# A gated recurrence on eight cores: a scan on VectorE for the state's low part, copies in halves, outputs on GpSimd

## The chip, the cores and the metric

The kernel runs on one Trainium2 chip with 8 cores. Each core takes 16 of the 128 sequences and works alone. The time is device microseconds of the slowest core.

## What is computed

For each of 128 sequences of T = 64 positions with 256 features, a gated recurrence runs over the positions (E = 256), and its states are added to x. The weights are 256x256; v stands for the sequence's condition times C plus a bias, computed once.

```python
def step(h, xs):
    xzt, xrt, xht = xs
    z = sigmoid(xzt + h @ U_z + vz)
    r = sigmoid(xrt + h @ U_r + vr)
    hh = tanh(xht + r * h @ U + vh)
    h_new = (1.0 - z) * h + z * hh
    return h_new, h_new
out = x + scan(step, h0=0)
```

## The kernel before, in words

**Layout.** Features lie on 128 partitions in NC = 2 halves, the B = 16 sequences of a core beside them, so a state is 128x32. TensorE holds the weights and takes 16 columns per half. Everything that a step adds before its sigmoid or tanh lies in PSUM: six banks `pre[parity][g]` (g is R, Z or H), each with the sums of a chunk of CHUNK = 16 positions. ScalarE seeds a bank with v (`seed`, L468 to L476), TensorE adds the products of x for the chunk (`project`, L336), 36 products of 256 columns per chunk, spread as `FILLERS` (L262) over the 15 steps before it, and then in each step the products of the state.

**High and low parts.** For exactness each operand is a high part and a low part: U as two f16 tensors (u_hi, u_lo), W and x in another format (w_hi, w_lo, x_hi, x_lo), the state h as h_hi and h_lo (f16), r*h as rh_hi and rh_lo. A product is hi*hi + lo*hi + hi*lo. States carry a factor STATE = 4096; `back` scales on ScalarE take scales out again.

**The guess.** The high parts needn't be exact; the low part makes up the rest. So a step first makes a guess of r and of hh from high parts alone (`times_u_guess`, L328, into the second halves of r_ps and hh_ps), and with it rh_hi and h_hi early: h_hi = s + z*hh_guess. TensorE multiplies these while the exact hh and r are being made; only the low parts wait for them. `seed_guess` (L478) copies the sums of four positions (GROUP) into the guess's place.

**One step t**, engine by engine:

- TensorE (L426 to L453): waits for rh_hi: guess of hh, u_hi and u_lo of H times rh_hi, one product of x, waits for rh_lo: its four matmuls (`hh_summed`), the other one or two products of x. Waits for h_hi: guess of r, u_hi and u_lo of R, u_hi of Z for step t+1; waits for h_lo: R times h_lo (`r_summed`), then u_lo of Z and Z times h_lo (`z_summed`). Each such group is four matmuls (2 halves in, 2 out). Most use the "framed" operands, 16 columns with 32 zeros beside them (`times_u_framed`, L320).
- ScalarE (L519 to L562): r, keep = 1 - z (a sigmoid with a negative scale), z, hh_guess, in two of four steps a guess's seed, hh, then in some steps one large copy (SEED_STEPS, X_HI_STEP: 128x512), r_guess.
- VectorE (L645 to L695), all of them `combine` (a scalar_tensor_tensor, recorded as L629) on 128x32: rh = r*h, rh_lo, s = keep*h, q_guess = z*hh_guess, h_hi = s + q_guess, hi_less_s, then q = z*hh, h_lo = q - hi_less_s, h_new = s + q, and rh_hi = r_guess*h_hi. In steps 1, 2, 4 and 5 of a chunk it makes a quarter of the next chunk's x_lo (L687), and every fourth step four positions of the output y = h/4096 + x (`result`, L640; L695).
- GpSimd: at the start x_lo of chunk 0 (L303) and u_hi of H (L307); then nothing.
- SP: all transfers. After the loads it waits for y_ready and stores y by chunks (L291 to L294).

The order on each engine is written out by hand, and semaphore counts (L216 to L241) say which instruction of a step another waits for. Instructions of VectorE that need the result of the one before wait on a semaphore as well.

Of the kernel before, what the change touches and what calls it, by code (L numbers as in the profile page):

```python
# [23 lines left out]
ALU = mybir.AluOpType  # L24
# [21 lines left out]
F32_BIAS, F32_ONE, F32_EXPONENT, F32_SIGN = 127, 1 << 23, 255 << 23, -(1 << 31)  # L46
# [5 lines left out]
HI_HI, LO_HI, HI_LO = range(3)  # L52

# [10 lines left out]
def gated_recurrence(nc, x, small, u_all, w_all, c_all, out):  # L64
# [4 lines left out]
    with ExitStack() as ctx:  # L69
# [27 lines left out]
        OF_U, OF_SUM, BACK, MINUS_BACK = range(4)  # L97
        scales = sb("scales", [P, 4, 3], I32)
# [9 lines left out]
        h_all = sb("h_all", [P, T, NC, B])  # L108
        y_sb = sb("y_sb", [P, T, NC, B])
# [21 lines left out]
        hh = hh_ps[:, 0:NC * B].rearrange("p (m b) -> p m b", m=NC)  # L131
# [145 lines left out]
        @block.sync  # L277
        def _(sp):
            for g in (R, Z, H):
                sp.dma_start(u_raw[:, g], u_all[g]).then_inc(u_loaded[g], 16)  # L280
            sp.dma_start(small_sb[:], small).then_inc(small_loaded, 16)
            for g in (Z, H):
                sp.dma_start(c_raw[:, g], c_all[g]).then_inc(c_loaded[g], 16)
            sp.dma_start(chunk_of(x_sb, 0), x[0]).then_inc(x_loaded[0], 16)
            sp.dma_start(c_raw[:, R], c_all[R]).then_inc(c_loaded[R], 16)
            for g in SEEDING:
                sp.dma_start(w_raw[:, g], w_all[g]).then_inc(w_loaded[g], 16)
            for c in range(1, CHUNKS):
                sp.dma_start(chunk_of(x_sb, c), x[c]).then_inc(x_loaded[c], 16)

            for t0, n in STORES:  # L291

                sp.wait_ge(y_ready, 1 + [a + b for a, b in GROUPS].index(t0 + n))
                sp.dma_start(out[:, t0:t0 + n], y_sb[:, t0:t0 + n]).then_inc(y_stored, 16)  # L294

            sp.wait_ge(y_stored, 16 * len(STORES))

        @block.gpsimd
        def _(pool):
            nc.gpsimd.memset(frames[:], 0.0).then_inc(frames_ready, 1)  # L300

# [4 lines left out]
            pool.wait_ge(scales_ready, 4)  # L306
            nc.gpsimd.tensor_scalar(u_hi[:, H], u_raw[:, H], scale_of(OF_U, H), None,  # L307
                                    ALU.mult).then_inc(u_hi_ready[H], 1)

        @block.tensor  # L310
        def _(pe):
# [15 lines left out]

            def times_u_guess(t, g, name):  # L328
# [7 lines left out]
            def project(c, products):  # L336

                mm = None
                for g, m, part, k in products:
                    weights, moving = ((w_hi, x_hi), (w_lo, x_hi), (w_hi, x_lo))[part]  # L340
                    if m == 0 and k == 0:
                        if part == HI_HI:

                            pe.wait_ge(seeded[g], c + 1)
                            if g == H or c == 0:
                                pe.wait_ge(x_hi_ready, c + 1)
# [77 lines left out]
            times_u_framed(1, Z, u_hi, "h_lo").then_inc(z_summed, 1)  # L424

            for t in range(1, T - 1):  # L426
# [35 lines left out]
        def _(act):  # L462
            def take_x_hi(c):

                act.wait_ge(x_loaded[c], 16)
                nc.scalar.copy(chunk_of(x_hi, c), chunk_of(x_sb, c)).then_inc(x_hi_ready, 1)  # L466

            def seed(c, g):  # L468
# [5 lines left out]
                nc.scalar.copy(pre[c % 2][g][:].rearrange("p t m b -> p t (m b)"),  # L474
                               v[:, g].rearrange("p m b -> p (m b)").unsqueeze(1).to_broadcast(
                                   [P, CHUNK, NC * B])).then_inc(seeded[g], 1)  # L476
# [22 lines left out]
            act.wait_ge(scales_ready, 4)  # L499
# [11 lines left out]
            seed(0, R)  # L511
            back = []
            for what, g in ((BACK, R), (BACK, Z), (MINUS_BACK, Z), (BACK, H)):
# [3 lines left out]
            back_r, back_z, minus_back_z, back_h = back  # L517

            for t in range(T):  # L519
# [26 lines left out]
                if t == 0:  # L546

                    act.wait_ge(h_made, q_count(t))
                    seed_guess(0, H)
                    take_x_hi(1)  # L550
                if at == X_HI_STEP and c + 2 < CHUNKS:
                    take_x_hi(c + 2)
                if at in SEED_STEPS and c + 1 < CHUNKS:
                    seed(c + 1, SEED_STEPS[at])

# [4 lines left out]
                if t % GROUP == GROUP - 2 and t + GROUP < T:  # L560
                    act.wait_ge(h_made, q_count(t))
                    seed_guess(t // GROUP + 1, H)  # L562

        @block.vector
        def _(dve):
# [25 lines left out]
            for what, sign, field in ((OF_SUM, -1, of_sum * F32_ONE), (OF_U, -1, of_u * F32_ONE),  # L591
                                      (BACK, 1, back * F32_ONE), (MINUS_BACK, 1, back * F32_ONE + F32_SIGN)):
# [22 lines left out]
            dve.wait_ge(scales_ready, 4)  # L615
            dve.wait_ge(frames_ready, 1)
# [23 lines left out]
            def result(y, h, x):  # L640

                return nc.vector.scalar_tensor_tensor(out=y, in0=h, scalar=1.0 / STATE, in1=x, op0=ALU.mult,
                                                      op1=ALU.add)

            for t in range(T - 1):  # L645
                c, at = divmod(t, CHUNK)
                h_old, h_new = h_all[:, max(t - 1, 0)], h_all[:, t]
                if t == 0:
# [4 lines left out]
                    dve.wait_ge(h_made, q_count(0))  # L653
                    combine(h_lo[:], h_new, h_hi[:], ALU.subtract).then_inc(h_lo_ready, 1)
# [3 lines left out]
                    combine(rh_hi[:], r, h_new, ALU.mult).then_inc(rh_made, 1)  # L658
                    continue

                rh_low(t)

                dve.wait_ge(gates_ready, keep_count(t))
                combine(s[:], keep[:], h_old, ALU.mult).then_inc(s_made, 1)
# [17 lines left out]
                if c + 1 < CHUNKS and at in X_LO_STEPS:  # L682
                    if at == X_LO_STEPS[0]:
                        dve.wait_ge(x_hi_ready, c + 2)
                    start = (c + 1) * CHUNK + X_LO_STEPS.index(at) * GROUP
                    part = slice(start, start + GROUP)
                    nc.vector.tensor_tensor(x_lo[:, part], x_sb[:, part], x_hi[:, part].bitcast(F32),  # L687
                                            ALU.subtract).then_inc(x_lo_ready[c + 1], 1)
# [10 lines left out]
            rh_low(t)  # L699
            dve.wait_ge(gates_ready, z_count(t))  # L700
            combine(s[:], keep[:], h_all[:, t - 1], ALU.mult).then_inc(s_made, 1)
            dve.wait_ge(s_made, q_guess_count(t - 1) + 1)
            result(x_plus_s[:], s[:], x_sb[:, t]).then_inc(x_plus_s_ready, 1)
# [41 lines left out]
```

## Time and profile before

| | |
|---|---|
| median of 3 runs | 149.52 us (149.44 to 149.64) |
| the profiled execution | 149.62 us |
| its span, slowest core (3) | 147.8 us |
| spans of the cores | 145.5 to 147.8 us |
| granted TensorE clock, mean | 0.965 to 0.977 |
| busy: TensorE, VectorE, ScalarE, GpSimd | 93%, 76%, 51%, 2% |
| instructions: VectorE, ScalarE, GpSimd | 680, 430, 7 |

A busy share says how much of the span an engine had something in flight. Matmuls are pipelined, so a TensorE that is busy 93% of the time may still have room between them. In the timeline each row is one instruction (or several alike, xN) with its start and its duration in us; what follows in brackets is the engine's idle time before it and what ended that. PE is TensorE, PEld its weight loads, DVE VectorE, ACT ScalarE, POOL GpSimd.

### The profile page before, as it was taken

To read this page: it belongs to the slowest core of one execution; us is meant where nothing else is said; L and a number is where in the kernel's file an instruction comes from. 1 tells how busy PE (TensorE), PEld (TensorE's weight loads), DVE (VectorE), ACT (ScalarE), POOL (GpSimd) and SP (SyncE) were. 2 spreads that over 40 slices of the span, in tenths; PEclk is the share of its full clock that TensorE was granted. 3 is DMA by queue.
4 is the path that set the end of the run, shared out by engine and by line. 5 is a ranking of instruction groups with operands and counts; after the bars stand their busy time and mean duration, and the time that the engine had idled before them with its cause. 6 is when DMAs were issued, how large, how long until landed. Compare 5 with 4: busy or idle time off the path is not lost.

```text
span 147.8 us, 7218 instructions; the slowest of 8 cores (145.5 to 147.8 us)
## 1 busy us (share of the span) xinstructions
PE 137.5 (93%) x2967; PEld 111.5 (75%) x2967; DVE 112.6 (76%) x680; ACT 76.1 (51%) x430; POOL 3.5 (2%) x7
## 2 busy tenths in 40 slices
PE   7579999999999999999999999999999899998982
PEld 2268998878888878788888788888887667776661
DVE  0543738888787888888788888887887878787873
ACT  3034346655555576555546566554545454545451
POOL 1007000000000000000000000000000000000000
PEclk9965599999999999999999999999999999999999
DMA  4998000000000020000000100000000100000100
GB/s 120 220 279 297 11 0 4 9 4 0 4 4 0 7 75 0 4 7 0 7 4 0 71 9 0 7 4 7 0 4 4 73 4 4 0 4 0 62 4 18
DMA packets 2913, 4.94 MB, mean 33 GB/s; under 512 B 704, under 2 KB 832, under 8 KB 2880
## 3 DMA queue, kind: packets, MB, share of 16 engines
q1 hardware_dynamic: 2880, 4.48, 9.8%
q8 instruction: 23, 0.38, 1.1%
q14 instruction: 10, 0.08, 0.2%
HBM read 3.43 MB, written 1.05 MB: 30 GB/s over the span
## 4 chain that ended last, share of the span: by engine, by line
PE 80%; DVE 7%; DMA 4%; ACT 3%; issue 2%; SPq 1%; DVEq 0%
PE pre L324 25%; PE pre L354 18%; PE pre L316 17%; PE r_ps L332 9%; PE hh_ps L332 5%; DMA c_raw<-c 4%; PE pre L365 3%; DVE rh L629 2%; DVE rh_lo L629 2%; PE hh_ps L373 2%; ACT r_ps L524 2%; DVE frames L629 1%; PE r_ps L373 1%; SPq L280 1%; ACT x_hi L466 0%
## 5 line engine op out<-in xcount | busy, mean ns | idle before, releaser
L324 PE MATMUL pre<-frames,u_hi 128*128 128x48 f16 x1008 | 60.3, 183 | 0.0
L324 PE MATMUL pre<-frames,u_lo 128*128 128x48 f16 x756 | 48.7, 183 | 0.0
L324 PEld LDWEIGHTS pre<-frames,u_hi 128*128 128x128 f16 x1008 | 43.2, 96 | 0.0
L324 PEld LDWEIGHTS pre<-frames,u_lo 128*128 128x128 f16 x756 | 32.4, 96 | 0.0
L544 ACT ACTIVATE hh_ps<-pre 128x32 f32<-128x32 f32 x64 | 11.7, 182 | 23.1 <-PE pre L316 21.2
L558 ACT ACTIVATE r_guess<-r_ps 128x32 f32<-128x32 f32 x62 | 12.2, 198 | 15.2 <-PE r_ps L332 15.2
L524 ACT ACTIVATE r_ps<-pre 128x32 f32<-128x32 f32 x63 | 11.5, 182 | 15.8 <-PE pre L316 14.4
L316 PE MATMUL pre<-rh_lo,u_hi 128*128 128x16 f16 x252 | 16.3, 173 | 3.1 <-DVE rh_lo L629 2.8
L316 PEld LDWEIGHTS pre<-rh_lo,u_hi 128*128 128x128 f16 x252 | 10.4, 96 | 10.9 <-DVE rh_lo L629 8.8
L332 PEld LDWEIGHTS r_ps<-frames,u_hi 128*128 128x128 f16 x248 | 10.5, 96 | 10.5 <-DVE frames L629 4.1
L629 DVE SCALAR_TENSOR_TENSOR rh<-r_ps,h_all 128x32 f32<-128x32 f32 x63 | 12.0, 191 | 7.5 <-ACT r_ps L524 6.5
L332 PE MATMUL r_ps<-frames,u_hi 128*128 128x48 f16 x248 | 16.6, 185 | 1.1 <-DVE frames L629 0.5
L332 PE MATMUL hh_ps<-frames,u_hi 128*128 128x48 f16 x248 | 16.9, 186 | 0.2 <-DVE frames L629 0.2
L316 PE MATMUL pre<-frames,u_hi 128*128 128x16 f16 x252 | 16.2, 173 | 0.0
L629 DVE SCALAR_TENSOR_TENSOR frames<-r_guess,frames 128x32 f16<-128x32 f32 x62 | 11.9, 192 | 4.2 <-ACT r_guess L558 1.2
L354 PE MATMUL pre<-x_lo,w_hi 128*128 128x256 f32 x48 | 14.8, 353 | 0.0
L354 PE MATMUL pre<-x_hi,w_lo 128*128 128x256 f32 x48 | 14.0, 347 | 0.0
L354 PE MATMUL pre<-x_hi,w_hi 128*128 128x256 f32 x48 | 13.8, 355 | 0.0
L629 DVE SCALAR_TENSOR_TENSOR rh_lo<-rh,frames 128x32 f16<-128x32 f32 x63 | 12.1, 192 | 2.2
L629 DVE SCALAR_TENSOR_TENSOR frames<-q,hi_less_s 128x32 f16<-128x32 f32 x62 | 11.9, 192 | 2.1
L629 DVE SCALAR_TENSOR_TENSOR frames<-s,q_guess 128x32 f16<-128x32 f32 x62 | 11.9, 192 | 2.1
L528 ACT ACTIVATE keep<-pre 128x32 f32<-128x32 f32 x63 | 12.4, 197 | 2.2
(60 smaller groups left out, 201.3 us busy)
## 6 DMA issues: line engine op xcount, KB each, us to landing
x_sb<-x_t SPq DMA_DIRECT2D x4, 256.0 KB, 8.5
u_raw<-u SPq DMA_DIRECT2D x3, 256.0 KB, 3.7
c_raw<-c SPq DMA_DIRECT2D x3, 256.0 KB, 6.2
w_raw<-w SPq DMA_DIRECT2D x3, 256.0 KB, 7.7
out<-y_sb SPq DMA_DIRECT2D x3, 256.0 KB, 2.1
out<-y_sb SPq DMA_DIRECT2D x1, 192.0 KB, 2.1
out<-y_sb SPq DMA_DIRECT2D x1, 48.0 KB, 1.5
small_sb<-small SPq DMA_DIRECT2D x1, 19.0 KB, 5.6
```

What stands on the lines that cost most here:

```text
L280: sp.dma_start(u_raw[:, g], u_all[g]).then_inc(u_loaded[g], 16)
L316: mm = nc.tensor.matmul(sums(t, g)[:, m], weights[:, g, k, m * P:(m + 1) * P], moving[:, k], start=False, stop=last and k == NC - 1, skip_ ...
L324: mm = nc.tensor.matmul(out_wide, weights[:, g, k, m * P:(m + 1) * P], framed[name][:, k, part], start=False, stop=False, skip_group_check ...
L332: mm = nc.tensor.matmul(out_wide, u_hi[:, g, k, m * P:(m + 1) * P], framed[name][:, k, part], start=False, stop=False, skip_group_check=True)
L354: mm = nc.tensor.matmul(chunk_sums(c, g, m), weights[:, g, k, m * P:(m + 1) * P], chunk_of(moving, c)[:, :, k], start=False, stop=False, s ...
L365: return nc.tensor.matmul(bank[:], zero.to_broadcast([P, P]), zero.to_broadcast([P, 512]), start=True, stop=True)
L373: mm = nc.tensor.matmul(v_ps[g][:, m], c_raw[:, g, k, m * P:(m + 1) * P], cond_t[:, k], start=(g != H and m + k == 0), stop=(k == NC - 1), ...
L524: nc.scalar.activation(r, sums(t, R), ACT.Sigmoid, scale=back_r).then_inc(r_ready, 1)
L528: nc.scalar.activation(keep[:], sums(t, Z), ACT.Sigmoid, scale=minus_back_z).then_inc(gates_ready, 1)
L544: nc.scalar.activation(hh, sums(t, H), ACT.Tanh, scale=back_h).then_inc(hh_ready, 1)
L558: nc.scalar.activation(r_guess[:].rearrange("p m b -> p (m b)"), guess_sums(t + 1, R), ACT.Sigmoid, scale=back_r).then_inc(r_guess_ready, 1)
L629: return nc.vector.scalar_tensor_tensor(out=place, in0=a, scalar=scale, in1=b, op0=ALU.mult, op1=op)
```

## The change

- **A scan makes h_lo.** In place of q and h_lo one `tensor_tensor_scan` over 64 elements per partition: it runs through pairs of factors (0, 4096*z) and terms (hh, s - h_hi), result = factor*previous + term, so each second result is 4096*z*hh + s - h_hi = h_lo. It writes f16 into `row`, where h_lo is each second element. The tanh of hh goes into `terms` in SBUF. q and h_new are still made, behind it, rh_hi now between them.
- **keep goes.** VectorE makes minus_s = (z-1)*h_old instead, between rh and rh_lo, from z; it also makes z_state = 4096*z (one more instruction).
- **TensorE's order.** u_lo of Z moves in front of the wait for h_lo; Z times h_lo uses `row` (`times_u_h_lo`); two products of x stand ahead of the wait for rh_lo in place of one, and the products' order changes.
- **Copies of ScalarE.** Seeds of chunk 1 move ahead of the loop; those of chunks 2 and 3 and x_hi of chunks 2 and 3 are made in halves of 128x256, behind r_guess.
- **GpSimd** makes x_lo in eight pieces of 128x64 per chunk, and y in two instructions per group (h/4096 into h_plain, then + x).

```diff
@@ sb tensors @@
-        keep = sb("keep", [P, NC, B])
+        factors = sb("factors", [P, NC, B, 2])
+        terms = sb("terms", [P, NC, B, 2])
+        z_state, hh, s_less_hi = factors[:, :, :, 1], terms[:, :, :, 0], terms[:, :, :, 1]
+        row = sb("row", [P, EDGE + NC * B + EDGE, 2], F16)
+        scanned = row[:, EDGE:EDGE + NC * B]
+        h_lo_row = row[:, :, 1]
@@ steps @@
-        SEED_STEPS = {0: H, 1: R, 3: Z}
-        X_HI_STEP = 13
-        X_LO_STEPS = (1, 2, 4, 5)
+        SEED_STEPS = {-1: (H, 0), 0: (H, 1), 1: (R, 0), 3: (R, 1), 4: (Z, 0), 5: (Z, 1)}
+        X_HI_STEPS = {12: 0, 13: 1}
+        HALF = CHUNK // 2
+        X_LO_STEPS = range(1, 9)
...
-                    ((H, HI_HI), (R, HI_HI), (H, LO_HI), (R, LO_HI), (R, HI_LO), (H, HI_LO),
-                     (Z, HI_HI), (Z, LO_HI), (Z, HI_LO))
+                    ((H, HI_HI), (H, LO_HI), (R, HI_HI), (R, LO_HI), (Z, HI_HI), (Z, LO_HI),
+                     (R, HI_LO), (H, HI_LO), (Z, HI_LO))
@@ sync @@
-                sp.wait_ge(y_ready, 1 + [a + b for a, b in GROUPS].index(t0 + n))
+                sp.wait_ge(y_ready, t0 + n)
@@ gpsimd @@
+            nc.gpsimd.memset(row[:], 0.0).then_inc(frames_ready, 1)
+            nc.gpsimd.memset(factors[:], 0.0).then_inc(frames_ready, 1)
...
+            for t in range(T - 1):
+                c, at = divmod(t, CHUNK)
+                if c + 1 < CHUNKS and at in X_LO_STEPS:
+                    if at == X_LO_STEPS[0]:
+                        pool.wait_ge(x_hi_ready, part_count(c + 1))
+                    n = CHUNK // len(X_LO_STEPS)
+                    start = (c + 1) * CHUNK + X_LO_STEPS.index(at) * n
+                    part = slice(start, start + n)
+                    nc.gpsimd.tensor_tensor(x_lo[:, part], x_sb[:, part], x_hi[:, part].bitcast(F32),
+                                            ALU.subtract).then_inc(x_lo_ready[c + 1], 1)
+                if t % GROUP == GROUP - 1 or t == T - 2:
+                    t0 = t // GROUP * GROUP
+                    group = slice(t0, t + 1)
+                    pool.wait_ge(h_made, h_count(t))
+                    nc.gpsimd.tensor_scalar(h_plain[:, group], h_all[:, group], 1.0 / STATE, None,
+                                            ALU.mult).then_inc(h_plain_ready, 1)
+                    if t0 % CHUNK == 0:
+                        pool.wait_ge(x_loaded[c], 16)
+                    pool.wait_ge(h_plain_ready, t // GROUP + 1)
+                    nc.gpsimd.tensor_tensor(y_sb[:, group], h_plain[:, group], x_sb[:, group],
+                                            ALU.add).then_inc(y_ready, t + 1 - t0)
@@ tensor @@
-                project(todo, products[:1])
+                project(todo, products[:2])
                 pe.wait_ge(rh_lo_ready, t)
                 times_u(t, H, u_hi, rh_lo, last=True).then_inc(hh_summed, 1)
-                project(todo, products[1:])
+                project(todo, products[2:])
...
                 times_u_framed(t + 1, Z, u_hi, "h_hi")
+                times_u_framed(t + 1, Z, u_lo, "h_hi")
                 pe.wait_ge(h_lo_ready, t + 1)
                 times_u(t + 1, R, u_hi, h_lo, last=True).then_inc(r_summed, 1)
-                times_u_framed(t + 1, Z, u_lo, "h_hi")
-                times_u_framed(t + 1, Z, u_hi, "h_lo").then_inc(z_summed, 1)
+                times_u_h_lo(t + 1, Z).then_inc(z_summed, 1)
@@ scalar @@
+            act.wait_ge(guess_marked, 1)
+            for g in (H, R, Z):
+                seed(1, g)
...
-                if t:
-                    nc.scalar.activation(keep[:], sums(t, Z), ACT.Sigmoid, scale=minus_back_z).then_inc(gates_ready, 1)
                 nc.scalar.activation(z[:], sums(t, Z), ACT.Sigmoid, scale=back_z).then_inc(gates_ready, 1)
+                if t == 0:
+                    take_x_hi(1)
@@ vector @@
+                combine(rh[:], h_old, r, ALU.mult).then_inc(rh_made, 1)
+                dve.wait_ge(gates_ready, z_count(t))
+                nc.vector.scalar_tensor_tensor(out=minus_s[:], in0=z[:], scalar=1.0, in1=h_old, op0=ALU.subtract,
+                                               op1=ALU.mult).then_inc(s_made, 1)
                 dve.wait_ge(rh_made, rh_count(t))
                 combine(rh_lo[:], rh[:], rh_hi[:], ALU.subtract).then_inc(rh_lo_ready, 1)
...
+                nc.vector.tensor_single_scalar(z_state, z[:], STATE, ALU.mult).then_inc(h_made, 1)
                 dve.wait_ge(s_made, q_guess_count(t))
-                combine(h_hi[:], s[:], q_guess[:], ALU.add).then_inc(h_made, 1)
+                combine(h_hi[:], q_guess[:], minus_s[:], ALU.subtract).then_inc(h_made, 1)
                 dve.wait_ge(h_made, h_hi_count(t))
-                combine(hi_less_s[:], h_hi[:], s[:], ALU.subtract).then_inc(h_made, 1)
+                combine(s_less_hi, minus_s[:], h_hi[:], ALU.subtract, scale=-1.0).then_inc(h_made, 1)
+                dve.wait_ge(h_made, s_less_hi_count(t))
                 dve.wait_ge(hh_ready, t + 1)
-                z_times(q[:], hh).then_inc(h_made, 1)
-                dve.wait_ge(h_made, q_count(t))
-                combine(h_lo[:], q[:], hi_less_s[:], ALU.subtract).then_inc(h_lo_ready, 1)
-                combine(h_new, s[:], q[:], ALU.add).then_inc(h_made, 1)
-                dve.wait_ge(h_made, h_count(t))
+                nc.vector.tensor_tensor_scan(scanned.rearrange("p kb two -> p (kb two)"),
+                                             factors[:].rearrange("p k b two -> p (k b two)"),
+                                             terms[:].rearrange("p k b two -> p (k b two)"),
+                                             0.0, ALU.mult, ALU.add).then_inc(h_lo_ready, 1)
+                combine(q[:], z_state, hh, ALU.mult).then_inc(h_made, 1)
                 dve.wait_ge(r_guess_ready, t)
                 combine(rh_hi[:], r_guess[:], h_hi[:], ALU.mult).then_inc(rh_made, 1)
...
+                dve.wait_ge(h_made, q_count(t))
+                combine(h_new, q[:], minus_s[:], ALU.subtract).then_inc(h_made, 1)
```

## Rows read from the trace of the kernel before

**Rows 1.** The page, part 2: granted TensorE clock in 40 slices, tenths.

```profile
PEclk9965599999999999999999999999999999999999
```

**Rows 2.** Timeline, ScalarE, r's sigmoid: start us, duration us, what [idle before <-releaser].

```profile
21.72 0.18 ACT L524 ACTIVATE r_ps<-pre 128x32 f32<-128x32 f32 x1
...
24.05 0.18 ACT L524 ACTIVATE r_ps<-pre 128x32 f32<-128x32 f32 x1 [0.24 <-PE pre L316]
...
140.45 0.18 ACT L524 ACTIVATE r_ps<-pre 128x32 f32<-128x32 f32 x1 [0.34 <-PE pre L316]
...
144.38 0.18 ACT L524 ACTIVATE r_ps<-pre 128x32 f32<-128x32 f32 x1 [0.27 <-PE pre L316]
```

**Rows 3.** Timeline of one step, 82.3 to 84.2 us (L316 multiplies h_lo, then rh_lo).

```profile
82.33 0.18 ACT L544 ACTIVATE hh_ps<-pre 128x32 f32<-128x32 f32 x1 [0.39 <-PE pre L316]
...
82.55 0.18 DVE L629 SCALAR_TENSOR_TENSOR q<-z,hh_ps 128x32 f32<-128x32 f32 x1
...
82.58 0.26 PE L324 MATMUL pre<-frames,u_hi 128*128 128x48 f16 x4
...
82.68 0.26 PE L324 MATMUL pre<-frames,u_lo 128*128 128x48 f16 x4
...
82.77 0.19 DVE L629 SCALAR_TENSOR_TENSOR frames<-q,hi_less_s 128x32 f16<-128x32 f32 x1
...
83.01 0.26 PE L316 MATMUL pre<-frames,u_hi 128*128 128x16 f16 x4
...
83.31 0.18 ACT L524 ACTIVATE r_ps<-pre 128x32 f32<-128x32 f32 x1 [0.34 <-PE pre L316]
...
83.52 0.19 DVE L629 SCALAR_TENSOR_TENSOR rh<-r_ps,h_all 128x32 f32<-128x32 f32 x1
...
83.61 0.19 ACT L529 ACTIVATE z<-pre 128x32 f32<-128x32 f32 x1
...
83.75 0.19 DVE L629 SCALAR_TENSOR_TENSOR rh_lo<-rh,frames 128x32 f16<-128x32 f32 x1
...
83.96 0.18 DVE L629 SCALAR_TENSOR_TENSOR q_guess<-z,hh_guess 128x32 f32<-128x32 f32 x1
...
84.00 0.26 PE L316 MATMUL pre<-rh_lo,u_hi 128*128 128x16 f16 x4 [0.18 <-DVE rh_lo L629]
84.18 0.19 DVE L629 SCALAR_TENSOR_TENSOR frames<-s,q_guess 128x32 f16<-128x32 f32 x1
```

**Rows 4.** Groups by line and shape: engine, op, names, shapes xcount | busy us, mean ns.

```profile
L528 ACT ACTIVATE keep<-pre 128x32 f32<-128x32 f32 x63 | 12.4, 197 | 2.2
...
L474 ACT COPY pre<-v 128x512 f32<-128x512 f32 x12 | 7.0, 585 | 2.2 <-DVE v L604 2.2
...
L488 ACT COPY hh_ps<-pre 128x128 f32<-128x128 f32 x16 | 4.3, 271 | 0.4 <-DVE h_all L629 0.4
L642 DVE SCALAR_TENSOR_TENSOR y_sb<-h_all,x_sb 128x128 f32<-128x128 f32 x15 | 4.3, 284 | 0.0
...
L600 DVE TENSOR_TENSOR v_plain<-hh_ps,small_sb 128x64 f32<-128x64 f32 x1 | 0.2, 225 | 2.8 <-PE hh_ps L373 2.8
```

**Rows 5.** Timeline, ScalarE, t=0: the waits before z and hh.

```profile
17.99 0.20 ACT L529 ACTIVATE z<-pre 128x32 f32<-128x32 f32 x1 [1.93 <-PE pre L354]
19.87 0.18 ACT L544 ACTIVATE hh_ps<-pre 128x32 f32<-128x32 f32 x1 [1.68 <-PE pre L354]
```

**Rows 6.** Timeline of core 5: VectorE, then GpSimd.

```profile
10.88 1.22 DVE L604 TENSOR_TENSOR v<-v_plain,scales 128x64 f32<-128x64 f32 x1
12.01 0.47 DVE L567 TENSOR_SCALAR w_hi<-w_raw,scales 128x512 fp32r<-128x512 f32 x1
...
10.74 1.27 POOL L303 TENSOR_TENSOR x_lo<-x_sb,x_hi 128x512 fp32r<-128x512 f32 x1 [9.52 <-ACT x_hi L466]
```

**Rows 7.** Timeline of core 4: VectorE, then GpSimd.

```profile
11.87 0.85 DVE L567 TENSOR_SCALAR w_hi<-w_raw,scales 128x512 fp32r<-128x512 f32 x1 [1.06 <-DMA w_raw<-w]
...
11.17 1.27 POOL L303 TENSOR_TENSOR x_lo<-x_sb,x_hi 128x512 fp32r<-128x512 f32 x1 [9.95 <-ACT x_hi L466]
```

More of the change, by code:

```diff
@@ L326, in times_u_framed, with times_u_h_lo @@
                 return mm
+            def times_u_h_lo(t, g):
+                bank = pre[t // CHUNK % 2][g][:].rearrange("p t m b -> p (t m b)")
+                for k in range(NC):
+                    for m in range(NC):
+                        at = (t % CHUNK * NC + m) * B
+                        before = EDGE if k == 0 and at >= EDGE else 0
+                        behind = EDGE if k == NC - 1 and at + B + EDGE <= 512 else 0
+                        start = EDGE + k * B
+                        mm = nc.tensor.matmul(bank[:, at - before:at + B + behind],
+                                              u_hi[:, g, k, m * P:(m + 1) * P],
+                                              h_lo_row[:, start - before:start + B + behind],
+                                              start=False, stop=False, skip_group_check=True)
+                return mm
             def times_u_guess(t, g, name):
@@ L423, in _ @@
             times_u_framed(1, Z, u_lo, "h_hi")
-            times_u_framed(1, Z, u_hi, "h_lo").then_inc(z_summed, 1)
+            times_u_h_lo(1, Z).then_inc(z_summed, 1)
             for t in range(1, T - 1):
@@ L462, in _, with take_x_hi, seed @@
         def _(act):
-            def take_x_hi(c):
+            def take_x_hi(c, start=0, n=CHUNK):
                 act.wait_ge(x_loaded[c], 16)
-                nc.scalar.copy(chunk_of(x_hi, c), chunk_of(x_sb, c)).then_inc(x_hi_ready, 1)
-            def seed(c, g):
+                part = slice(c * CHUNK + start, c * CHUNK + start + n)
+                nc.scalar.copy(x_hi[:, part], x_sb[:, part]).then_inc(x_hi_ready, 1)
+            def seed(c, g, start=0, n=CHUNK):
                 read = (c - 1) * CHUNK
@@ L473, in seed @@
                     act.wait_ge(ready, count)
-                nc.scalar.copy(pre[c % 2][g][:].rearrange("p t m b -> p t (m b)"),
+                nc.scalar.copy(pre[c % 2][g][:, start:start + n].rearrange("p t m b -> p t (m b)"),
                                v[:, g].rearrange("p m b -> p (m b)").unsqueeze(1).to_broadcast(
-                                   [P, CHUNK, NC * B])).then_inc(seeded[g], 1)
+                                   [P, n, NC * B])).then_inc(seeded[g], 1)
             def seed_guess(j, g, skip=0):
@@ L511, in _ @@
             seed(0, R)
+            act.wait_ge(guess_marked, 1)
+            for g in (H, R, Z):
+                seed(1, g)
             back = []
-            for what, g in ((BACK, R), (BACK, Z), (MINUS_BACK, Z), (BACK, H)):
+            for what, g in ((BACK, R), (BACK, Z), (BACK, H)):
                 register = act.alloc_register()
@@ L560, in _ @@
                 if t % GROUP == GROUP - 2 and t + GROUP < T:
-                    act.wait_ge(h_made, q_count(t))
                     seed_guess(t // GROUP + 1, H)
+                if at in X_HI_STEPS and c + 2 < CHUNKS:
+                    take_x_hi(c + 2, X_HI_STEPS[at] * HALF, HALF)
+                if at in SEED_STEPS and 0 < c < CHUNKS - 1:
+                    g, half = SEED_STEPS[at]
+                    seed(c + 1, g, half * HALF, HALF)
+                if at == CHUNK - 1 and c + 2 < CHUNKS:
+                    g, half = SEED_STEPS[-1]
+                    seed(c + 2, g, half * HALF, HALF)
         @block.vector
@@ L638, in z_times, with result @@
                 return combine(place, z[:], of_hh, ALU.mult, scale=STATE)
-            def result(y, h, x):
-                return nc.vector.scalar_tensor_tensor(out=y, in0=h, scalar=1.0 / STATE, in1=x, op0=ALU.mult,
+            def result(y, h, x, scale=1.0 / STATE):
+                return nc.vector.scalar_tensor_tensor(out=y, in0=h, scalar=scale, in1=x, op0=ALU.mult,
                                                       op1=ALU.add)
@@ L646, in _ @@
                 c, at = divmod(t, CHUNK)
-                h_old, h_new = h_all[:, max(t - 1, 0)], h_all[:, t]
+                h_new = h_all[:, t]
                 if t == 0:
@@ L652, in _ @@
                     z_times(h_new, hh).then_inc(h_made, 1)
-                    dve.wait_ge(h_made, q_count(0))
-                    combine(h_lo[:], h_new, h_hi[:], ALU.subtract).then_inc(h_lo_ready, 1)
+                    dve.wait_ge(h_made, h_count(0))
+                    combine(h_lo, h_new, h_hi[:], ALU.subtract).then_inc(h_lo_ready, 1)
                     low_of_u(H)
                     dve.wait_ge(r_ready, 1)
-                    combine(rh_hi[:], r, h_new, ALU.mult).then_inc(rh_made, 1)
+                    combine(rh_hi[:], h_new, r, ALU.mult).then_inc(rh_made, 1)
@@ L679, in _ @@
                 dve.wait_ge(r_guess_ready, t)
                 combine(rh_hi[:], r_guess[:], h_hi[:], ALU.mult).then_inc(rh_made, 1)
[L682 to L688, printed above, removed]
@@ L701, in _ @@
-            combine(s[:], keep[:], h_all[:, t - 1], ALU.mult).then_inc(s_made, 1)
+            rh_low_and_minus_s(t)
             dve.wait_ge(s_made, q_guess_count(t - 1) + 1)
-            result(x_plus_s[:], s[:], x_sb[:, t]).then_inc(x_plus_s_ready, 1)
+            result(x_plus_s[:], minus_s[:], x_sb[:, t], -1.0 / STATE).then_inc(x_plus_s_ready, 1)
             dve.wait_ge(hh_ready, T)
```

77 lines of the change are left out of this document (32 added, 45 removed).

## The prediction

> **What bounds the kernel now.** I read the page first. The profiled execution took 149.62 us, 0.10 us above the median of the runs, with a span of 147.8 us on the slowest core; every sum below is made against 149.62 and 0.10 us is taken off at the end. A difference under 0.2% (0.3 us) can't be told from no change here. The granted clock is 0.9 of full speed or more from the seventh of the 40 slices on [rows 1], so after some 22 us TensorE runs at its upper level and the change has nothing to win or lose there.
>
> The starts of r's sigmoid on ScalarE cut the loop into steps [rows 2]. From t=1 (21.72) to t=63 (144.38) lie 62 steps in 122.66 us. Late in the loop a step takes (144.38 - 140.45) / 2 = 1.965 us; 62 of these would be 121.83, so only 0.83 us is excess, 0.37 of it in the first step (2.33 us). The rest sits in seven steps, each some 0.07 us long over the rest, around big copies on ScalarE.
>
> What makes 1.965 is the timeline of one step [rows 3]. TensorE busy at 93% looks like the bound, but follow the starts: hh's tanh at 82.33, q on VectorE 82.55, h_lo 82.77, TensorE with h_lo 83.01, r's sigmoid 83.31, rh 83.52, rh_lo 83.75, TensorE with rh_lo 84.00, and 0.30 us after it (as r after h_lo's products) the next tanh. Each begins 0.21 to 0.30 us after its predecessor: a ring of latencies of 1.97 us, in which every link waits for the one before. Four links are VectorE instructions. The change is worth what it does to this ring.
>
> **The scan.** It replaces q and h_lo in the ring. Now hh to TensorE takes 83.01 - 82.33 = 0.68 us. Afterwards hh goes to SBUF, as keep does now: 197 ns [rows 4] in place of some 182, so the scan starts 0.22 + 0.015 = 0.235 us after hh. TensorE starts 0.24 us after h_lo, which itself lasts 0.19, so 0.05 us lie behind the instruction. No row shows a scan. It writes 64 elements: a 128x64 tensor_tensor takes 225 ns [rows 4], the lower bound. Each element needs a multiply by the result before it and then an add, as if 128 elements went through: a 128x128 instruction takes 284 ns, and this is the value I take, being nearest to two dependent steps per element; 350 ns (another 64 elements at the slope of these two rows) is the far end. New stretch: 0.235 + 0.284 + 0.05 = 0.57 us, saving 0.11 in each of 62 steps, 7.0 us. At 225 ns it would be 10.7 us, at 350 ns 2.9 us. The Trainium skill (DVE: opcode table, instruction layouts, handler registers and perf-mode slots, section Datapath and trigger behaviour) says that the built-in scan routes its state backward and runs at half throughput; no run here shows it yet, and it speaks against the lower bound.
>
> **Do the other orders still fit?** VectorE issues an independent instruction 0.11 us after the last and a dependent one after 0.22 (rh_lo 83.75, s between, q_guess 83.96, then h_hi, which needs it, 84.18) [rows 3]. Let r start at 0. rh stands at 0.22. minus_s follows at 0.33, in front of rh_lo, and needs z. Without keep, and with the eight Z products of u_lo and h_lo cut to four behind R's sum, z can start at 0.10 and end at 0.29, so minus_s is ready at 0.32: it fits by 0.01 us and rh_lo keeps 0.44. q_guess 0.55, the added z_state 0.66, h_hi 0.77 (0.87 in rows 3: 0.10 earlier), s_less_hi 0.99, scan 1.22. hh also allows 1.22 (rh_lo 0.44, TensorE 0.69, hh 0.99, scan 1.22): two chains that meet. h_hi reaches TensorE at 1.01; 20 matmuls in five groups of four, 0.10 apart (82.58 and 82.68 in rows 3), end at 1.51, before the scan's result at 1.55. So z_state, s_less_hi and the moved Z group cost nothing, under the cover of hh and of the scan; without that cover each would cost 0.1 us a step. The new step is 1.85 us. The second product ahead of rh_lo's wait falls in TensorE's gap before 0.69; rh_hi, now ahead of h_new, keeps its place. h_new follows rh_hi and ends at about the next r, 0.2 us before rh wants it.
>
> **Copies and start.** A 512-element copy by ScalarE takes 585 ns and a 128-element one 271 [rows 4], so a half takes about 375 and fits between r_guess and the next r (0.3 to 0.4 us); of the 0.83 us excess 0.7 goes. Three seeds of chunk 1 move ahead of z at t=0: 3 x 0.585 = 1.76 us, into an idle time of 1.93 us; x_hi of chunk 1 goes into the 1.68 us before hh [rows 5]. TensorE's first projections end both, so the cost is nothing; if the seeds came late by all they could, 0.2 us of z, still hidden by hh at 19.87. The two extra memsets on GpSimd end long before it has other work. At the end SP waits for GpSimd's y of t=60 to 62, which by the upper prices below takes some 0.8 us, while step 63 runs 1.4 us from r to its last instruction: nothing.
>
> So without GpSimd: 149.6 - 7.0 - 0.7 = 141.9 us.
>
> **GpSimd's price.** The change gives GpSimd 24 pieces of x_lo (128x64) and for each of 16 groups a scaling and an addition of 128x128; VectorE loses 12 + 16 instructions of 0.25 to 0.28 us, which lay in its gap before rh and so save nothing more. But the trace shows what GpSimd does to VectorE. On core 5, v (two inputs in SBUF) starts at 10.88 while GpSimd's subtraction runs, and lasts 1.22 us, to 12.10, just after GpSimd's end at 12.01 [rows 6]. An instruction of that size alone takes 0.225 [rows 4]. On core 4 w_hi, with one input, starts at 11.87 while that subtraction runs (11.17 to 12.44) and takes 0.85 us, in place of 0.47 on core 5 [rows 6, 7]. VectorE stood still until the whole GpSimd instruction was over. In the new loop all but rh of VectorE's eleven instructions a step read two SBUF operands (z_state is of w_hi's kind).
>
> GpSimd took 1.27 us for 512 elements with two inputs: by proportion 0.32 for 128 and 0.16 for 64, or 0.39 and 0.25 if 0.1 us of it, an assumption, is fixed. The scaling has no row free of other work, so by proportion with one input fewer at most the addition's; it starts when h_new ends, when VectorE is free of such instructions for 0.34 us (until minus_s), and I give it nothing. The addition follows some 0.1 us after it and falls among dense VectorE work. From 0.33 to 1.25 and partly behind the scan, some 60% of the step, a delay passes into the ring: 16 x 0.32 x 0.6 = 3.1 us. Of the x_lo pieces about half find the gap or lie beside one: 24 x 0.6 x 0.16 x 0.5 = 1.1 us. Sum 4.2 us; the ends are 0 (all in gaps) and 9.6 (below). Forecast: 141.9 + 4.2 - 0.1 = 146.0 us.
>
> **Rivals.** *First, GpSimd costs next to nothing*: it waits its turn and its instructions slip into the gap before minus_s. For it: GpSimd would be busy for only some 1.1 us in four steps, and that gap is 0.34 us wide. Against it: core 5's row. Time: 141.8 us; 138.1 with the scan at 225 ns.
>
> *Second, slower: each GpSimd instruction holds VectorE for its whole length.* The addition takes hold in the hole between h_hi and s_less_hi (0.96) and both meeting chains wait: 16 x 0.36 = 5.8 us. x_lo pieces run one behind the other, without a wait between them, and half of the 24 hit at 0.25: 3.0 us. The scaling overhangs minus_s by 0.05: 0.8. Sum 9.6, so 151.4 us. It decides for slower once GpSimd's total passes 7.7 us, which is 0.14 us for each of its 56 instructions. For it: 1.22 us on core 5. Against it: part of the delays overlap, and those behind the scan touch only q and h_new. The Trainium skill (SBUF — State Buffer, Who interferes with whom) has this as an exclusive lock, held for the full instruction, between a VectorE instruction with two SBUF inputs and a GpSimd one that reads SBUF; the trace agrees (v's 1.22 us ending with GpSimd's), and by it the time is this rival's.
>
> *Third, z comes late.* minus_s stands ahead of rh_lo with 0.01 us to spare. If z started after hh_guess's order of now, 0.20 after r in place of 0.10, minus_s and rh_lo would slip by 0.10 us, 6.2 us in all, and 1.5 us of GpSimd's delays would be left beside it: 149.5 us, no change. For it: z starts 0.30 after r now; against it, half of that is keep and the other half four matmuls that are moved away.
>
> **How the numbers follow.** Forecast 0.44 (144 to 149.2, all faster), first rival 0.25, second 0.26, third 0.05. Faster by over 0.2%: 0.69; within: 0.05; slower: 0.26. The range 141.0 to 151.5 us leaves out the fastest scan (0.04) and the upper half of the second rival (0.13). The forecast's own range is 144 to 149.2.
>
> **What would show it.** Right: steps without GpSimd near 1.85 us, the scan near 0.28 us with TensorE 0.05 behind it, rh_lo still 0.44 behind r; in steps with a GpSimd instruction a VectorE one stretched to GpSimd's end, and steps of 2.0 to 2.2 us. Wrong: a scan over 0.40 us, which eats the gain; stretched instructions in most steps; rh_lo later than 0.50 behind r; TensorE starting with h_lo later than 0.1 us after the scan's end, which would make the guess's products the bound; or no stretched VectorE instruction at all.

## The result and the profile after

The changed kernel takes 156.12 us (155.94 to 156.33, 4 runs) against 149.51: 1.044 of the time before, 95% interval 1.042 to 1.046. Slower by 4.4%, where 146.0 was forecast and 151.5 was the upper end. Further down, a ratio is to the kernel before as measured beside that run: 149.75 us for e1 to e4, 149.80 for e5, e6, b1 and b2, and 150.63 for e7 to e10.

The page of the changed kernel, parts 1 and 2 (TensorE, GpSimd and its granted clock):

```profile
span 154.2 us, 7328 instructions; the slowest of 8 cores (151.5 to 154.2 us)
...
PE 134.3 (87%) x2967; PEld 110.1 (71%) x2967; DVE 111.9 (73%) x713; ACT 71.6 (46%) x375; POOL 26.4 (17%) x65
...
PEclk9965599999999999999999879999999999999997
```

Nothing is saturated, as before; VectorE even has a smaller share. The loop tells more. r's sigmoids in the timeline of ScalarE, t=1 and t=63, which answer to [rows 2]:

```profile
21.68 0.18 ACT L582 ACTIVATE r_ps<-pre 128x32 f32<-128x32 f32 x1 [1.48 <-PE pre L356]
...
150.69 0.18 ACT L582 ACTIVATE r_ps<-pre 128x32 f32<-128x32 f32 x1 [0.31 <-PE pre L356]
```

129.01 us for 62 steps, 6.35 more than before: all of the loss (156.01 - 149.62 = 6.39 between the profiled executions) lies in the loop. The steps without GpSimd take 1.99 to 2.00 us, but for five, against 1.965; forecast was 1.85. The steps in which GpSimd makes y take 2.16 to 2.29, and one 2.39; three more, into which its last piece of x_lo reaches, take 2.04 to 2.05. Of the five, the first takes 2.36, and t=33 takes 2.68 at a lower clock (last section). The other three, t=3 (2.13), t=13 (2.27) and t=42 (2.35), are long on all eight cores at the full clock. One quiet step, which answers to [rows 3] (L602 is hh, the VectorE row behind it s_less_hi, L735 the scan, L356 the products of rh_lo and then of h_lo):

```profile
51.12 0.18 ACT L582 ACTIVATE r_ps<-pre 128x32 f32<-128x32 f32 x1 [0.16 <-PE pre L356]
...
51.40 0.19 DVE L687 SCALAR_TENSOR_TENSOR rh<-h_all,r_ps 128x32 f32<-128x32 f32 x1 [0.29 <-ACT r_ps L582]
...
51.62 0.19 DVE L687 SCALAR_TENSOR_TENSOR rh_lo<-rh,frames 128x32 f16<-128x32 f32 x1
...
51.87 0.26 PE L356 MATMUL pre<-rh_lo,u_hi 128*128 128x16 f16 x4
...
52.17 0.20 ACT L602 ACTIVATE terms<-pre 128x32 f32<-128x32 f32 x1 [0.57 <-PE pre L356]
52.18 0.19 DVE L687 SCALAR_TENSOR_TENSOR terms<-minus_s,frames 128x32 f32<-128x32 f32 x1
...
52.47 0.29 DVE L735 TENSOR_TENSOR_SCAN row<-factors,terms 128x64 f16<-128x64 f32 x1
...
52.82 0.26 PE L356 MATMUL pre<-row,u_hi 128*128 128x16 f16 x4
...
53.11 0.18 ACT L582 ACTIVATE r_ps<-pre 128x32 f32<-128x32 f32 x1
```

Here is VectorE in the long step t=13:

```profile
47.13 0.19 DVE L687 SCALAR_TENSOR_TENSOR rh<-h_all,r_ps 128x32 f32<-128x32 f32 x1 [0.30 <-ACT r_ps L582]
47.53 0.19 DVE L695 SCALAR_TENSOR_TENSOR minus_s<-z,h_all 128x32 f32<-128x32 f32 x1 [0.21 <-ACT hh_guess L591]
```

minus_s starts 0.40 behind rh in place of 0.11, though its z had ended at 47.16. What holds it is open; the three such steps cost 0.75 us together.

Go round the ring of the quiet step: r to rh 0.28 (before: 0.21), rh to rh_lo 0.22, to TensorE 0.25, to hh 0.30, hh to the scan 0.30 (forecast 0.235), scan to TensorE 0.35 (forecast 0.33), to r 0.29. Two links are 0.065 longer than forecast and one 0.02: the 0.15 that separates 2.00 from 1.85. Both long links end at a VectorE instruction that waits for two semaphores; each VectorE link of the ring in [rows 3] had one wait. In the changed code rh waits for h_made and then r_ready, the scan for h_made (s_less_hi) and then hh_ready. The chain that ended last shows what lies between r and rh (start, duration, what; "issue" is time in which the engine waits for nothing that the profile shows):

```profile
51.12 0.19 ACT r_ps L582
51.31 0.03 issue
51.34 0.02 DVEq L692
51.36 0.04 issue
51.40 0.19 DVE rh L687
```

DVEq is VectorE's sequencer, and L692 is the line of the wait for r_ready, the one written last. It has a row of its own behind r, and rh comes another 0.06 us after that row's start. L734, the scan's wait for hh_ready, has such rows too, 62 of 0.021 us.

The step behind it follows the end of a group, and GpSimd makes y (GpSimd and VectorE):

```profile
53.16 0.53 POOL L342 TENSOR_SCALAR h_plain<-h_all 128x128 f32<-128x128 f32 x1 [7.26 <-DVE h_all L687]
...
53.62 0.19 DVE L687 SCALAR_TENSOR_TENSOR rh_lo<-rh,frames 128x32 f16<-128x32 f32 x1
...
53.83 0.48 POOL L347 TENSOR_TENSOR y_sb<-h_plain,x_sb 128x128 f32<-128x128 f32 x1
53.95 0.42 DVE L687 SCALAR_TENSOR_TENSOR frames<-q_guess,minus_s 128x32 f16<-128x32 f32 x1
...
54.28 0.87 POOL L336 TENSOR_TENSOR x_lo<-x_sb,x_hi 128x64 fp32r<-128x64 f32 x3
...
54.40 0.24 DVE L687 SCALAR_TENSOR_TENSOR terms<-minus_s,frames 128x32 f32<-128x32 f32 x1
54.68 0.34 DVE L735 TENSOR_TENSOR_SCAN row<-factors,terms 128x64 f16<-128x64 f32 x1
```

h_hi takes 0.42 in place of 0.19 and ends at 54.37, 0.06 behind the end of GpSimd's addition (54.31); the pieces of x_lo then stretch s_less_hi and the scan. This is the hold seen in [rows 6].

### The profile page after: what moved, and what is told of

Same layout as the page of the kernel before. It is cut to its first block, busy times and chain, and to the rows that moved or that the text cites. A ratio compares the mean times of both kernels' runs of the same rounds, so it can differ in the third digit from the quotient of the medians.

```text
span 154.2 us, 7328 instructions; the slowest of 8 cores (151.5 to 154.2 us)
## 1 busy us (share of the span) xinstructions
PE 134.3 (87%) x2967; PEld 110.1 (71%) x2967; DVE 111.9 (73%) x713; ACT 71.6 (46%) x375; POOL 26.4 (17%) x65
## 4 chain that ended last, share of the span: by engine, by line
PE 52%; DVE 26%; ACT 6%; issue 6%; DMA 5%; SPq 2%; DVEq 1%
PE pre L364 17%; PE pre L356 11%; PE pre L408 9%; PE r_ps L386 8%; DVE frames L687 6%; DVE rh L687 6%; ACT r_ps L582 6%; DMA c_raw<-c 5%; DVE rh_lo L687 4%; DVE minus_s L695 3%; DVE q_guess L687 2%; PE pre L419 2%; DVE factors L727 2%; PE hh_ps L386 1%; PE r_ps L427 1%
## 5 line engine op out<-in xcount | busy, mean ns | idle before, releaser
L364 PE MATMUL pre<-frames,u_hi 128*128 128x48 f16 x756 | 45.7, 184 | 0.0
L602 ACT ACTIVATE terms<-pre 128x32 f32<-128x32 f32 x64 | 12.8, 200 | 35.0 <-PE pre L356 33.5
L687 DVE SCALAR_TENSOR_TENSOR rh<-h_all,r_ps 128x32 f32<-128x32 f32 x63 | 11.8, 188 | 18.7 <-ACT r_ps L582 18.5
L356 PEld LDWEIGHTS pre<-rh_lo,u_hi 128*128 128x128 f16 x252 | 10.5, 97 | 18.2 <-DVE rh_lo L687 17.9
L356 PE MATMUL pre<-rh_lo,u_hi 128*128 128x16 f16 x252 | 16.3, 173 | 7.8 <-DVE rh_lo L687 6.8
L735 DVE TENSOR_TENSOR_SCAN row<-factors,terms 128x64 f16<-128x64 f32 x62 | 18.3, 296 | 5.6 <-DVE terms L687 0.4
L356 PE MATMUL pre<-row,u_hi 128*128 128x16 f16 x252 | 16.2, 173 | 0.2 <-DVE row L735 0.2
L376 PE MATMUL pre<-row,u_hi 128*128 128x48 f16 (+1 forms) x252 | 16.3, 183 | 0.0
L687 DVE SCALAR_TENSOR_TENSOR frames<-q_guess,minus_s 128x32 f16<-128x32 f32 x62 | 15.3, 247 | 0.0
L687 DVE SCALAR_TENSOR_TENSOR terms<-minus_s,frames 128x32 f32<-128x32 f32 x62 | 12.4, 200 | 2.1
L585 ACT ACTIVATE z<-pre 128x32 f32<-128x32 f32 x64 | 12.6, 197 | 0.6 <-PE pre L408 0.4
L419 PE MATMUL pre<-const-float32-0.0 128*128 128x512 f16 x29 | 11.9, 497 | 0.8 <-PEq L783 0.8
```

The costliest lines, as they stand in the source:

```text
L356: mm = nc.tensor.matmul(sums(t, g)[:, m], weights[:, g, k, m * P:(m + 1) * P], moving[:, k], start=False, stop=last and k == NC - 1, skip_ ...
L364: mm = nc.tensor.matmul(out_wide, weights[:, g, k, m * P:(m + 1) * P], framed[name][:, k, part], start=False, stop=False, skip_group_check ...
L376: mm = nc.tensor.matmul(bank[:, at - before:at + B + behind], u_hi[:, g, k, m * P:(m + 1) * P], h_lo_row[:, start - before:start + B + beh ...
L419: return nc.tensor.matmul(bank[:], zero.to_broadcast([P, P]), zero.to_broadcast([P, 512]), start=True, stop=True)
L602: nc.scalar.activation(hh, sums(t, H), ACT.Tanh, scale=back_h).then_inc(hh_ready, 1)
L687: return nc.vector.scalar_tensor_tensor(out=place, in0=a, scalar=scale, in1=b, op0=ALU.mult, op1=op)
```

## The experiments

**Waits.** Theory W, formed from the two long links: of two waits on an instruction the one written last is met in a step of its own ahead of the instruction, and costs some 0.06 us if it is the late one. e1 moves one line of the changed kernel:

```diff
-                dve.wait_ge(h_made, h_count(t - 1))
                 dve.wait_ge(r_ready, t)
+                dve.wait_ge(h_made, h_count(t - 1))
```

> Only the order in which rh's two waits are written is swapped (r_ready first, h_made second). Theory W (of two waits on one VectorE instruction the one written last is met by a step of its own ahead of the instruction, and costs some 0.06 us when it is the one that comes last): rh starts 0.21 to 0.22 us after r in place of 0.28, a step without GpSimd takes 1.94 us in place of 2.00, the whole some 152.2 us (0.06 x 62 = 3.9 less than 156.1). Rival O (rh is later because r in PSUM is now its second operand): nothing changes, 156.1. Rival X (two waits cost the same in any order): nothing changes.

Measured 152.44 us (1.016 of before, 1.013 to 1.019). Quiet steps take 1.93 to 1.94. Rivals X and O fall: only the order of two waits was changed. e2 also gives the scan one wait:

```diff
-   combine(s_less_hi, ...).then_inc(h_made, 1)
-   dve.wait_ge(h_made, s_less_hi_count(t))
-   dve.wait_ge(hh_ready, t + 1)
+   combine(s_less_hi, ...).then_inc(hh_ready, 1)
+   dve.wait_ge(hh_ready, 2 * t + 1)
```

> As e1, and s_less_hi counts on hh_ready, so that the scan has one wait for both of its inputs. Theory W: the scan starts 0.23 to 0.24 us after hh in place of 0.30, a step without GpSimd takes 1.87 to 1.88, the whole some 148.2. Rivals O and X for rh only: 152.2. Rival S (the scan itself starts slowly, whatever it waits for): as e1.

Measured 149.82 us, 1.001 of before (0.998 to 1.004): the loss of 4.4% is gone with no arithmetic changed, and rival S falls. Most quiet steps take 1.87 to 1.90, but the whole is 1.6 us above its expectation of 148.2: the steps in which GpSimd makes y still take up to 2.26, as with the double waits. In its timeline both links are short, r to rh 0.21 and hh to the scan 0.24:

```profile
79.26 0.18 ACT L582 ACTIVATE r_ps<-pre 128x32 f32<-128x32 f32 x1
...
79.47 0.19 DVE L687 SCALAR_TENSOR_TENSOR rh<-h_all,r_ps 128x32 f32<-128x32 f32 x1 [0.23 <-ACT r_ps L582]
...
80.24 0.20 ACT L602 ACTIVATE terms<-pre 128x32 f32<-128x32 f32 x1 [0.30 <-PE pre L356]
80.26 0.19 DVE L687 SCALAR_TENSOR_TENSOR terms<-minus_s,frames 128x32 f32<-128x32 f32 x1
...
80.48 0.29 DVE L734 TENSOR_TENSOR_SCAN row<-factors,terms 128x64 f16<-128x64 f32 x1
```

rh also got its operands exchanged by the change (h_old first, r in PSUM second). e10 undoes that alone:

```diff
-                combine(rh[:], h_old, r, ALU.mult).then_inc(rh_made, 1)
+                combine(rh[:], r, h_old, ALU.mult).then_inc(rh_made, 1)
```

> The changed kernel, with only the operands of rh swapped back (r first, h_old second). Theory W: nothing changes, 156.1, rh 0.28 after r. Rival O (the operand in PSUM as second input makes rh late): rh 0.21 after r, 152.

Measured 156.12 us, rh 0.28 behind r (51.18 to 51.46): the operands' order plays no part. To price the wait by itself it was put into the kernel before, ahead of the wait for r (b1) or behind it (b2):

```diff
+                dve.wait_ge(h_made, h_count(t - 1) if t > 1 else q_count(0))
                 dve.wait_ge(r_ready, t)
```

> The kernel before, with one more wait at rh, on h_made for h_new of the step before (long met), written ahead of the wait for r. Theory W: rh starts 0.28 us after r in place of 0.21, a step takes 2.03, the whole 149.5 + 62 x 0.06 = 153.4. Rival (an extra wait that is already met costs nothing): 149.5.

> As the one before, but with the extra wait written behind the wait for r. Theory W: the met wait is the one in a step of its own, so nothing changes: 1.965 a step, 149.5. If each second wait costs the same wherever it stands: 153.4.

b1: 153.88 us, 1.028 (1.025 to 1.031). b2: 150.06 us, 1.002 (0.999 to 1.004). The rows of b1, r and rh, 0.28 apart:

```profile
81.70 0.18 ACT L524 ACTIVATE r_ps<-pre 128x32 f32<-128x32 f32 x1 [0.18 <-PE pre L316]
...
81.98 0.19 DVE L629 SCALAR_TENSOR_TENSOR rh<-r_ps,h_all 128x32 f32<-128x32 f32 x1 [0.17 <-ACT r_ps L524]
```

and of b2, 0.22 apart, with the same two waits on the same instruction:

```profile
81.54 0.18 ACT L524 ACTIVATE r_ps<-pre 128x32 f32<-128x32 f32 x1
...
81.76 0.19 DVE L629 SCALAR_TENSOR_TENSOR rh<-r_ps,h_all 128x32 f32<-128x32 f32 x1 [0.18 <-ACT r_ps L524]
```

The wait written last, L633 in both, has a row of its own in either trace, each time in the step shown above (21 is its duration in ns, then its start). In b1:

```profile
L633 DVEq EVENT_SEMAPHORE  x1: 21/21/21, 81.9 to 81.9; - x1
```

In b2:

```profile
L633 DVEq EVENT_SEMAPHORE  x1: 21/21/21, 81.4 to 81.4; - x1
```

In b1 the row is the wait for r: it stands behind r's end (81.88), and rh has to follow it. In b2 it is the wait for h_new, and is over before r starts (81.54). So a wait that has long been met costs 0.065 us a step when the late one is written behind it, and nothing the other way round.

**GpSimd.** e3 is the changed kernel with x_lo and y made on VectorE behind h_new (the same eight pieces; y in one instruction, as before); e4 is e2 with the same.

```diff
+                    dve.wait_ge(h_made, h_count(t))
+                    result(y_sb[:, group], h_all[:, group], x_sb[:, group]).then_inc(y_ready, t + 1 - t0)
```

> The changed kernel with x_lo and y back on VectorE, behind h_new. If GpSimd's instructions hold VectorE (the forecast's mechanism), all steps but the first take 2.00 to 2.03, no VectorE instruction is stretched to 0.42, the loop is some 5 us shorter and the whole 151. If the 2.16 and 2.26 us steps come from ScalarE's copies, 155.5. If the dips of the granted clock come from TensorE's longer pauses in those steps, no core shows a step of 2.7 us any more.

> e2 and e3 together: each step 1.87 to 1.89, the loop 117 us, the whole some 143.3 us, below the kernel before (149.5) by 4%. If the guess's products become the bound once the waits are gone, 1.93 a step and 147.

e3: 151.85 us (1.014, 1.011 to 1.017), so GpSimd's work costs 4.3 us; the loop is 124.9. That includes a dip of the clock on the slowest core (last section): the four cores of the changed kernel without a dip have loops of 128.1 to 128.2, 3.3 us over e3's. All steps of e3 take 1.99 to 2.01 but four of 62 (2.36, 2.33, 2.35 and 2.08), so the steps of 2.16 and 2.26 did not come from ScalarE's copies; h_hi's mean is 192 ns against 247. e4: 145.86 us, 0.973 of before (0.969 to 0.976): below the kernel before, though 2.6 us above its expectation. Nearly all its quiet steps take 1.87 to 1.90, but those in which y is made 1.94 to 1.97, since y (0.29 us) has to wait for h_new and then holds back rh, 0.30 behind r:

```profile
51.96 0.18 ACT L561 ACTIVATE r_ps<-pre 128x32 f32<-128x32 f32 x1
...
52.05 0.29 DVE L684 SCALAR_TENSOR_TENSOR y_sb<-h_all,x_sb 128x128 f32<-128x128 f32 x1
...
52.26 0.18 DVE L666 SCALAR_TENSOR_TENSOR rh<-h_all,r_ps 128x32 f32<-128x32 f32 x1
```

e5 and e6 move one of the two kinds of work back to VectorE in e2.

> e2 with y back on VectorE, x_lo left on GpSimd. e2 took 149.8, e4 145.9: 3.9 us for all of GpSimd. By the forecast's prices x_lo is a quarter of it: 146.9, with y's steps at 1.94. By rival two's, a third: 147.2.

> e2 with x_lo back on VectorE, y left on GpSimd. By the forecast's prices three quarters of 3.9: 148.8; the step of a group's end at 2.05 to 2.15, since h_hi is held to the end of the addition (0.42 us).

e5: 147.13 us; e6: 149.04 us. Over e4 that is 1.3 us for x_lo and 3.2 for y, 4.5 against 3.9 for both. e5 isn't a clean price: without y's waits GpSimd makes its eight pieces in one go, and the steps with such a row of pieces take 2.79 us. Its timeline shows the hold at its plainest:

```profile
45.90 2.27 POOL L336 TENSOR_TENSOR x_lo<-x_sb,x_hi 128x64 fp32r<-128x64 f32 x8 [25.06 <-ACT x_hi L510]
46.09 0.19 DVE L676 SCALAR_TENSOR_TENSOR rh<-h_all,r_ps 128x32 f32<-128x32 f32 x1 [0.23 <-ACT r_ps L571]
46.22 0.33 DVE L684 SCALAR_TENSOR_TENSOR minus_s<-z,h_all 128x32 f32<-128x32 f32 x1
46.47 0.35 DVE L676 SCALAR_TENSOR_TENSOR rh_lo<-rh,frames 128x32 f16<-128x32 f32 x1
46.75 0.35 DVE L676 SCALAR_TENSOR_TENSOR q_guess<-z,hh_guess 128x32 f32<-128x32 f32 x1
```

rh, with one input in PSUM, runs at its 0.19; from minus_s on each VectorE instruction waits out one GpSimd piece, turn by turn.

**The scan.** e8 is e4 with q and h_lo in place of the scan, each with one wait:

```diff
-                nc.vector.tensor_tensor_scan(...).then_inc(h_lo_ready, 1)
                 combine(q[:], z_state, hh, ALU.mult).then_inc(h_made, 1)
+                dve.wait_ge(h_made, q_count(t))
+                combine(h_lo, q[:], s_less_hi, ALU.add).then_inc(h_lo_ready, 1)
```

> e4 without the scan: q = z_state*hh with one wait, then h_lo = q + s_less_hi with one wait, as before the change. The forecast's price for the scan (0.11 us a step): 1.98 a step, 145.9 + 6.8 = 152.7. If the scan brought nothing and the single waits all: 145.9.

152.34 us, 2.00 to 2.01 a step: the scan is worth 6.5 us, 7.0 forecast; the loops differ by 6.8 (124.8 against 118.0). e8 also prices the rest of the change: it has neither the scan, nor GpSimd's work, nor the double waits, and still takes 2.005 a step against 1.965, 0.04 more, of which 0.015 was forecast.

**A better version.** e7 makes y one step later; e9 also swaps TensorE's two waits ahead of r's guess.

```diff
-                if t % GROUP == GROUP - 1 or t == T - 2:
+                ended = t - 1
+                if ended > 0 and ended % GROUP == GROUP - 1:
...
-                    pe.wait_ge(guess_seeded[R], ...)
                 pe.wait_ge(h_made, h_hi_count(t))
+                if t == 1 or t % GROUP == GROUP - 2:
+                    pe.wait_ge(guess_seeded[R], ...)
```

> e4, with y of a group made one step later, right behind the issue of h_new, so that it needs no wait and starts some 0.1 us further ahead of rh. If rh is held back by y in e4 (steps of 1.94): those steps take 1.88, 15 x 0.06 = 0.9 us less, 145.0. If y's length itself is the cost: 145.9.

> e7, with TensorE's two waits ahead of r's guess swapped (h_hi first, the guess's seed second) in each fourth step. Theory W, on TensorE: h_hi's first matmul 0.25 us after h_hi in place of 0.34, the step 1.87 in place of 1.89, 0.3 us in all: 144.7. Otherwise 145.0.

e7: 145.28 us (0.963, 0.957 to 0.968); y's steps 1.87 to 1.88. e9: 144.77 us, 0.959 of before (0.954 to 0.965), the fastest. Against e4 (145.86) that is 0.7%; the ratios are further apart because the kernel before measured 150.63 beside e9 and 149.75 beside e4. In e7 h_hi stood at 55.98 and its first matmul at 56.32, in e9 55.91 and 56.16. So TensorE pays 0.09 us for the same order of waits, in one step of four. The wait written last has a row of its own here too (0.05 us): at 56.2 in e7, behind h_hi, and at 55.9 in e9, before h_hi ends.

## Why the prediction was wrong

- **The bound, right.** The ring set the time before and after: 2.00 a step is the sum of its seven links, and shortening two of them in e2 shortened the step.
- **The step that failed** is the one that placed rh and the scan ("rh stands at 0.22", "the scan starts 0.22 + 0.015 = 0.235 us after hh"). Those figures came from rows whose instructions have one wait. The change writes a wait ahead of r_ready at rh, and gives the scan two; the prediction read only which result came last and priced the second wait at nothing. It costs 0.065 us on each of the two links: 2 x 0.065 x 62 = 8.1 us over the steps of a quiet loop, which turns 146.0 into 154.1. Taking both away gave back less, 6.3 us (e2) and 6.0 without GpSimd (e3 to e4), mainly because in some steps something else then ends last: GpSimd's work in e2, y and TensorE's own double wait in e4. The trace of before has rows of such a wait too, 62 at L679, ahead of rh_hi; it is off the ring, and no row there prices the wait cleanly.
- **The rest of the miss.** Against the forecast's sum: TensorE behind the scan +1.2, the three long steps of open cause +0.75, the clock +0.8, the copies +0.25, GpSimd itself -0.9. With the 8.1 that is 10.2 us, and 10.1 were missed.
- **The scan**, 0.284 forecast, took 0.296 on the mean (292 ns in e9). The Trainium skill's half throughput (DVE: opcode table, instruction layouts, handler registers and perf-mode slots, Datapath and trigger behaviour) agrees with this trace: an elementwise instruction of 64 elements takes 225 ns, the scan 292, about as much as one of 128 elements (284) [rows 4]. TensorE followed 0.35 behind its start, 0.02 more than forecast, 1.2 us in all.
- **GpSimd**, 4.2 us forecast, cost 3.3 at the full clock and 4.3 with the dip. The mechanism held, and so did the shares: y makes 15 x 0.16 = 2.4 of the 3.3 (forecast 3.1 of 4.2). That the sum came near is in part luck. The addition lasts 0.48 us, not 0.32, and a piece of x_lo 0.32, not 0.16, but a third of the additions' time passed into the ring and not 60%. That VectorE stands until GpSimd's two-input instruction has ended agrees with the Trainium skill (SBUF — State Buffer, Who interferes with whom), by 0.42 us for h_hi. By that rule the one-input scaling, which reads SBUF, would hold VectorE as well; here it did not, and the measurement decides: minus_s and rh_lo start inside its 0.53 us and take their 0.19. The forecast gave it nothing too, but for another reason, that it would be over by minus_s.
- **Copies**: the 0.45 us of the seven steps around copies went, not 0.7 of the 0.83: the first step still takes 2.36 (2.33 before).
- **z in time, and the covers**: rh_lo stayed 0.22 behind rh with minus_s between, and TensorE's moved Z group cost nothing. Some of that is owed to the late rh: in e2, where rh is in time, rh_lo comes 0.24 behind it. The third rival did not happen. The second was on the right side, but for another reason: GpSimd's 4.3 us do not reach the 7.7 that it needed. The first falls by the stretched instructions.
- **The clock**: the prediction read the page of before and saw nothing to lose there. A dip cost the slowest core 0.8 us (0.13 in t=32, 0.68 in t=33), below.

## What to carry to other kernels

In a ring of latencies count waits as well as instructions: give an instruction on it one wait (let two producers count on one semaphore), or write the wait that comes last first. Take each start-to-start price from a row with as many waits as the instruction to be placed. Work moved to an idle engine isn't free if both read SBUF: here the work of 28 instructions that fitted VectorE's gaps cost 4.3 us on GpSimd; before moving work off an engine, look whether it lies on the path at all.

## What was not expected of the hardware

The order in which two waits are written decides 0.065 us on VectorE and 0.09 on TensorE (b1 against b2, e7 against e9). The one written last is met in a row of its own ahead of the instruction; when it is the late one, the instruction starts that much later.

The granted clock dipped in the middle of the loop. Stretches of the changed kernel's slowest core (columns: busy us and instructions of TensorE, its loads, VectorE, ScalarE, GpSimd; granted clock; DMA):

```profile
53.10:55.10 2.00, 1.33 (x40) 1.04 (x38) 1.64 (x9) 0.98 (x6) 1.80 (x5) 1.00 0.00 0
84.00:86.00 2.00, 1.93 (x53) 1.60 (x50) 1.55 (x12) 1.15 (x6) 0.00 (x0) 1.00 0.05 8
86.00:88.00 2.00, 1.32 (x38) 1.12 (x35) 1.63 (x9) 0.93 (x6) 1.79 (x5) 0.85 0.00 0
88.00:90.00 2.00, 2.00 (x35) 1.81 (x33) 1.27 (x10) 0.88 (x5) 0.06 (x1) 0.50 0.37 135
```

TensorE, held up behind VectorE in a step with GpSimd (1.32 of 2.00 us busy, 1.93 before), went from its upper level to the lower one of 1.2 GHz (0.50), and the step at 88.41 took 2.68 us. Four of the eight cores had a step of 2.40 or more in the middle of the loop; core 0, without one, has a loop of 128.24 against 129.01. In e3 and e4, without GpSimd in the loop, no core had one. Nor had any in the kernel before. What exactly makes it fall stays open: the stretch from 53.10 has the same pause (1.33 us busy) and no dip.
